# The product delta*u of the next tile on VectorE behind the last softplus join, in place of GpSimd at the end of group 4

**Profile.** The page is one execution under the profiler, slowest core; times in us unless marked ns, Lnnn a source line. Parts: engine busy times, 40 slices in busy tenths (PEclk is TensorE's granted clock), DMA queues, the critical chain, the costliest instruction groups (busy, mean ns, idle before and its releaser), DMA issues. The chain is left out here.

```text
span 8688.1 us, 82225 instructions
## 1 busy us (share of the span) xinstructions
PE 6655.9 (77%) x15536; PEld 2388.6 (27%) x15536; DVE 7112.3 (82%) x14849; ACT 3473.7 (40%) x4919; POOL 5655.2 (65%) x4570
## 2 busy tenths in 40 slices
PE   6777776789767777679977677767997777776799
PEld 1111111255211111125511111113551111111355
DVE  6999999854699999985479999998537999999863
ACT  4444544222444444421254454442234444444222
POOL 6888888320688888822068888882207888888220
PEclk6666666899666665689966656668996666566899
DMA  5666666200566666610056665661005666666100
GB/s 145 161 173 170 165 170 167 65 9 15 142 166 171 170 162 172 169 56 9 17 143 170 171 168 165 172 167 49 10 17 152 172 168 163 170 170 166 42 9 20
DMA packets 363945, 1073.30 MB, mean 124 GB/s; under 512 B 43056, under 2 KB 61880, under 8 KB 361400
## 3 DMA queue, kind: packets, MB, share of 16 engines
q1 hardware_dynamic: 363448, 1068.36, 45.5%
HBM read 992.69 MB, written 75.50 MB: 123 GB/s over the span
## 5 line engine op out<-in xcount | busy, mean ns | idle before, releaser
L478 POOL TENSOR_TENSOR arena<-arena 128x512 f32<-128x512 f32 x2048 | 2681.1, 1323 | 697.7 <-DVE arena L1396 310.0
L487 POOL TENSOR_TENSOR arena<-arena 128x512 f32<-128x512 f32 x2048 | 2539.4, 1269 | 374.4 <-DMA arena<-scr 361.2
L993 ACT ACTIVATE p_six<-arena,a_neg 128x512 f32<-128x512 f32 x1536 | 1053.6, 690 | 2147.6 <-DVE p_six L1377 1063.2
L612 PE MATMUL p_six<-arena,w_spread 32*128 32x512 f32 x1024 | 904.9, 978 | 532.9 <-DVE arena L1328 530.2
L631 PE MATMUL p_y<-arena,gather 128*32 128x512 f32 x4096 | 837.6, 904 | 38.6 <-POOL arena L478 38.6
L1369 DVE TENSOR_TENSOR p_six<-p_six,arena 128x256 f32<-128x256 f32 x2048 | 772.1, 423 | 6.0 <-POOL arena L487 6.0
L1372 DVE TENSOR_TENSOR arena<-p_six,arena 128x256 f32<-128x256 f32 x2048 | 764.3, 415 | 0.0
L523 POOL TENSOR_TENSOR arena<-img 128x320 f32<-128x320 f32 x256 | 194.6, 797 | 814.5 <-DVE st L1526 474.8
L606 PE MATMUL p_misc<-arena,copy_b 32*128 32x512 f32 x512 | 523.7, 1124 | 242.7 <-ACT arena L975 237.3
L523 POOL TENSOR_TENSOR arena<-arena 128x320 f32<-128x320 f32 x128 | 93.2, 761 | 853.0 <-PE p_six L822 688.2
L975 ACT ACTIVATE arena<-p_misc 128x512 f32<-128x512 f32 x512 | 303.0, 592 | 704.8 <-PE p_misc L606 704.0
(11 more groups left out here) (173 smaller groups left out, 12498.0 us busy)
## 6 DMA issues: line engine op xcount, KB each, us to landing
arena<-scr SPq DMA_DIRECT2D x1536, 512.0 KB, 5.1
arena<-scr SPq DMA_DIRECT2D x512, 256.0 KB, 5.3
scr<-arena SPq DMA_DIRECT2D x448, 128.0 KB, 3.6
xt<-in_x_pair SPq DMA_DIRECT2D x64, 256.0 KB, 4.9
arena<-in_x SPq DMA_DIRECT2D x4, 4096.0 KB, 12.2
out<-arena SPq DMA_DIRECT2D x32, 512.0 KB, 2.7
wx<-in_block SPq DMA_DIRECT2D x8, 1920.0 KB, 8.5
c_dsc<-in_dsc SPq DMA_DIRECT2D x1, 768.0 KB
```

The source lines that it names most:

```text
L478: nc.gpsimd.tensor_tensor(S[:, gi % 2, q, :], S[:, gi % 2, q, :], crep[:, buf, q, :], ALU.mult).then_inc(w_ready, 1)
L487: nc.gpsimd.tensor_tensor(g[:, gi % 2, q, :], du_s[:, q, :], brep[:, q, :], ALU.mult).then_inc(g_done, 1)
L612: mm(dec[:, q, :], w_spread[QS[q], gi % GPH, :], delta[QS[q], buf, gi // GPH, :], start=True, stop=True).then_inc(delta_mm, 1)
L993: fn(dec[:, q, :], src, ACT.Exp, scale=a_neg[:, gi:gi + 1]).then_inc(exp_done if q else exp0_done, 1)
```

**Starting point.**

| What | Value |
| --- | --- |
| median of three executions | 8705.23 us (8704.21 to 8707.65) |
| the profiled execution, its span | 8689.92 us, 8688.1 us |
| VectorE busy in the whole span | 7112.3 us (82%) |
| GpSimd busy | 5655.2 us (65%) |
| TensorE busy | 6655.9 us (77%) |
| ScalarE busy | 3473.7 us (40%) |
| stretch 100 to 1500 us (scan of the first image): VectorE busy | 1313.96 us of 1400 |
| the same stretch: GpSimd, ScalarE, TensorE busy | 1230.70, 663.50, 999.42 us |
| the product `du` on GpSimd (L503) | 60 times, median 2347 ns |

**Computes.**

```python
delta = jax.nn.softplus(dts + b_dt)
def step(hst, inp):
    d_t, u_t, B_t, C_t = inp
    dA = jnp.exp(d_t[:, :, None] * A)
    hst = dA * hst + (d_t * u_t)[:, :, None] * B_t[:, None, :]
    y_t = jnp.einsum('bdn,bn->bd', hst, C_t)
    return (hst, y_t)
...
_, ys = lax.scan(step, h0, scan_in)
```

**Patch.** GpSimd's product behind its group 4 goes, with its wait for the third join. VectorE makes the same product, right behind the third join of group 4 and ahead of the first instruction of group 5. It waits for that join itself and raises `delta_ok`, as GpSimd did.

```diff
@@ GpSimd, tile_steps @@
                     for q in (3, 2, 1):
                         weigh_c(T, T.buf, gi, gi, q)
-                    if gi == 4 and not T.last:
-                        nb = 1 - T.buf
-                        pool.wait_ge(soft_vec, T.at(DSTEPS, 2 * DSTEPS))
-                        nc.gpsimd.tensor_tensor(du[:, nb, :, :], delta[:, nb, :, :], u[:, nb, :, :],
-                                                ALU.mult).then_inc(delta_ok, 1)
@@ VectorE, tile_steps @@
                     if soft:
                         delta_step(T, nb, 1, 2)
+                        delta_step(T, nb, 1, 3)
                     if shared:
```

**Effect.** The edit cost 0.58% of the run time.

| | before | after |
| --- | --- | --- |
| median of three executions | 8705.23 us | 8755.8 us (8751.48 to 8759.26) |
| ratio of the times, 95% interval | | 1.0058 [1.0039, 1.0078] |
| span of the profiled execution | 8688.1 us | 8749.6 us |
| VectorE busy | 7112.3 us | 7235.7 us |
| GpSimd busy | 5655.2 us | 5521.8 us |

The kernel is slower by 50.6 us, 0.58%, or 0.84 us for each of the 60 tiles that the change touches. GpSimd has 133 us less work and VectorE is busy for 123 us more. That is nearly twice the 69 us that 60 products of 1.15 us would have made, so the first thing to look at is the product itself. The first fence is its line in the changed kernel: count, shortest, median and longest duration in ns, first and last start.

A forecast was written before the change was run, and what follows sets the result against it. The prediction took VectorE to set the scan's pace: 1.15 us added less 0.5 us absorbed leaves 0.65 us per tile, times 60 = 39 us. It predicted 8743 us, slower by 0.43%, range 8708 to 8775 us.

The forecast's parts named there:

- VectorE sets the pace in the scan, so an instruction in its chain shows.: Scan: VectorE is busy 1313.96 of 1400 us, most waits trace back to it, so its chain's delay mostly goes through.
- The product costs 1.15 us in the chain.: VectorE, 60 of 64 tiles: 1224 ns from first tiles, less some 0.07 us overlap; 69 us in all if nothing absorbs it.
- Product and GpSimd's multiplication are in each other's way, and the product holds up GpSimd.: Behind group 4's third join: sharing memory, the product should again slow GpSimd's multiplication, 2.24 us beside the join, 1.26 us alone.
- GpSimd's products and the writes behind them come 1 us earlier.: Group 6: GpSimd loses 2.35 us of work but waits for VectorE's first group 5 state, so only about 1 us earlier.
- Only 0.4 to 0.6 us per tile are absorbed.: Per tile, later waits absorb 0.4 to 0.6 us of the added 1.15 us, leaving 0.65 us.
- the wait for the sum over states: VectorE's wait of 0.38 us for TensorE's sum, fed by GpSimd's earlier products; it was to go.
- Group 6 was taken as set by VectorE: Group 6: ScalarE's exponentials waited last for VectorE, in other tiles for the reload by some tenths; VectorE's delay mostly passes on.
- The other side: if the reload starts the chain, 8665 us.: Most tiles: data 1 us earlier, VectorE's 2 us waiting per tile swallows the product; chance of faster by over 0.2%: 0.12.

**Why the prediction was right in direction and near in size, and where it missed.**

The main cause of the slowdown is that the change makes VectorE's chain 2.21 us longer in each of 60 tiles, and 0.94 us of it are a wait: the product reads both factors from the memory that GpSimd's multiplication is just reading, and it stands until that one is done (2167 ns against 1224 ns without GpSimd). About 1.2 us per tile come back, as VectorE waits less for TensorE's sums and for ScalarE's exponentials, which wait less for data read back from memory, and 1.0 us remains by the profiled executions, 0.84 us by the medians, which is the 50.6 us measured. With the same product on VectorE two instructions later, where it starts ahead of GpSimd's multiplication, it took 1212 ns and the kernel 8696.86 us, 0.9996 of the time before.

Point by point:

- *VectorE sets the pace in the scan, so an instruction in its chain shows.* Held. A product of two columns that waited for GpSimd cost 46.4 us more than one that didn't.
- *The product costs 1.15 us in the chain.* Missed: 2.21 us. The 1224 ns were read from first tiles, where GpSimd isn't working beside it. Of the 1.06 us that were missing, 0.94 us are the wait; the other 0.12 us is that the product starts 1.32 us behind the start of the third join (996.24 and 994.92), where the next instruction had started 1.20 us behind it before. At a place without the wait, two instructions later, the product did cost 1.14 us: VectorE needed 12.02 us from its first multiplication of group 5 to the multiplication of `du` into `z`, and 10.88 us with the product ahead of that stretch.
- *Product and GpSimd's multiplication are in each other's way, and the product holds up GpSimd.* The first half held, the second was the wrong way round. GpSimd's multiplication had been waiting since the third join and went first; the product behind it waited. The Trainium skill, page "SBUF — State Buffer", section "Who interferes with whom", says that a VectorE instruction with two inputs in that memory (SBUF) contends with a GpSimd instruction that reads there, and that "Issue order, not op shape, decides who blocks." The traces agree in both orders: 0.94 us on VectorE where GpSimd was first, and, with the product two instructions later, 0.91 us on GpSimd (2.18 against 1.27 us) where VectorE was.
- *GpSimd's products and the writes behind them come 1 us earlier.* Missed for the changed kernel: the writes start 11.59 us behind the third join, before 11.50 us. GpSimd waits out what it saved, because the first state of group 5 that it needs sits behind the product. With the product two instructions later, where it doesn't wait, they did come 1.2 us earlier (10.31 us).
- *Only 0.4 to 0.6 us per tile are absorbed.* Missed: about 1.2 us. The stretch that ends with the wait for the sum over states gave 0.35 us, most of it that wait, as was named; groups 6 and 7 gave 0.48 and 0.29 us. Group 6 was taken as set by VectorE, with the reload (the data read back from memory) late only in some tiles and by some tenths. That was read from a tile in which ScalarE waited for VectorE last, and in that tile group 6 took 10.29 us; over the 60 tiles of the kernel before it took 10.28 to 12.68 us, in 32 of them more than 10.35 us. ScalarE's exponentials waited for such data over the whole span 347.0 us in 94 places before, and 136.0 us in 39 places after. In the changed kernel the writes behind which the data are read back start 8.18 us behind VectorE's first multiplication of group 5, against 10.30 us before, so the data are there in time more often, and group 6 takes 10.29 us. It does so too in the three kernels that were made from the changed one.
- *The other side: if the reload starts the chain, 8665 us.* It was right that data read back late hold VectorE up, in about half of the tiles, and the end of that is the likely source of most of the 1.2 us (0.48 us in group 6 alone). It didn't decide the sign because the product cost 2.21 us. Nor did the data come earlier, as it had them, but VectorE later: against the third join the writes stayed where they were. No run makes VectorE later while GpSimd keeps its product, so how much of the 1.2 us is owed to the freed GpSimd is not shown. With GpSimd freed and the product left out but for two columns that don't wait, the kernel ran at 8651.02 us.

The sum was 1.15 - 0.5 = 0.65 us per tile, 39 us; it became 2.21 - 1.2, or 1.0 us by the two profiled executions and 0.84 us by the medians. Both terms were too small, by 1.06 and by 0.7 us, so that 8743 us (39 us more than 8705.23 us would be 8744) came near 8755.8 us by errors that mostly cancel, which is luck.

**What to carry to other kernels.**

When work moves from GpSimd to VectorE, ask what GpSimd does at the very moment of the new place: here a product with both operands in the memory that GpSimd reads waited for GpSimd's running instruction to end, with 1024 columns and with 2. Look for a place where it starts first, or behind instructions with one operand in the accumulators; a place two instructions later was worth 54 us here by the two ratios. And take a duration from an instance with the same neighbours, since the profile counted such a wait as busy time (2167 ns in place of 1224 ns) and left no idle time to find.

**What the runs showed of the hardware.**

Who started first decided who waited, and the wait lasted to the end of the other's instruction: a product of 2 columns took 1103 ns behind GpSimd's multiplication and ended with it (990.51 and 990.50 us), and it took 157 ns with one factor from the accumulators. VectorE got no precedence by running back to back: GpSimd's multiplication, which the profile has starting 0.16 us behind the third join, came ahead of the product that followed that join in all 60 tiles (the product took 2166 to 2169 ns in each).
